# Attention with layer norm in one core's stream: value products in one block, input casts on ScalarE, another order in the first group

## Chip, cores, metric

One core of one Trainium2 chip. The metric is device time in microseconds (us) from launch to end, median of several runs. The profile is one execution taken by the hardware profiler; times inside it count from its first instruction. A few names are used throughout: TensorE (PE in the rows; PEld is its weight load), VectorE (DVE), ScalarE (ACT), GpSimd (POOL), SyncE (SP), SBUF and PSUM.

## What is computed

Graph attention with a residual and a layer norm, in fp32, over 64 graphs of 128 nodes with 384 features and 12 heads of 32:

```python
q, k, v = x @ Wq.T, x @ Wk.T, x @ Wv.T + bv            # each split in 12 heads of 32
a = einsum('bnhd,bmhd->bhnm', q, k) * 384**-0.5 + adj[:, None]
a = softmax(where(all(a == 0, -1, keepdims), -inf, a)); a = nan_to_num(a)
o = einsum('bhnm,bmhd->bnhd', a, v).reshape(64, 128, 384) @ Wo.T + bo
out = layernorm(x + o, eps=1e-5)
```

## The kernel before

**Tiles.** Four graphs make a group; there are 16 groups. The 384 features are three chunks of 128, and a chunk holds four heads. A unit is one chunk of one graph: four heads of 128x128 logits. A group has 12 units, u = 4 x chunk + graph. Every engine has its own instruction stream with semaphores; the order in each is written by hand. Group 0 has a stream of its own (first_group), groups 1, 2 to 14 (a hardware loop) and 15 run `body`, and a last body ends group 15.

**Precision.** A matrix product in fp32r takes three passes: high part times high part, low times high, high times low. The high part of the transposed input, xT_hi, is a cast of xT_raw (round_xT, L545, VectorE; in group 1 first_round_xT, L387, ScalarE); the low part, xT_lo, is xT_raw minus xT_hi, on GpSimd (L289). The value products' result gets the same split: round_oT (L381, ScalarE) and low_oT (L531, VectorE).

**One group on TensorE.** Six projections project_qk(g, i) (L775, nine matmuls of 512 columns each; i even makes keys of chunk i / 2, odd makes queries), copied to SBUF by ScalarE (copy_qk, L363). scores(g, c) (L814, 32 matmuls of 32x128) writes four PSUM banks, ps_scores. VectorE adds the adjacency and takes the row minimum (minus_logits, L489), ScalarE exponentiates (exp_unit, L353), VectorE makes row scales (absolute_max, L498; scale_of_rows, L516; first_scale_of_rows, L520, the same in four small instructions), GpSimd scales the probabilities (L283). TensorE transposes them into the ps_scores banks again (L829), ScalarE copies them to probs_T (copy_probs_T, L371; three in the first group on VectorE, L552), a ring of 8 units. values(g, c) (L837, 32 matmuls of 128x32) needs probs_T, project_v (L794) and project_out (L803) are the v and output projections, VectorE adds the biases and the residual.

**The order in a body.** Step s of body g runs values of what value_chunks (L166) lists, scores(g, s), first_half (L856), transposes and second_half (L881):

- s = 0: values (g-1, 0) and (g-1, 1), scores(g, 0), project_qk 2 and 3, transposes (g-1, 2), project_qk 4 and 5
- s = 1: values (g-1, 2), scores(g, 1), project_v 0 to 2, transposes (g, 0), project_v 3, project_out(g-1, 0)
- s = 2: scores(g, 2), project_out(g-1, 1 to 3), transposes (g, 1), project_qk(g+1, 0) and (g+1, 1)

scores(g, c) begins with a wait for both copies of its chunk:

```python
            def scores(g, c, prev):
                pe.wait_ge(qk_copied, at(g, 2 * NC, 2 * c + 1))
```

In step s = 2 ScalarE runs exp_unit 8 and 9, four copies of transposed probabilities, exp_unit 10, copy_qk(g+1, 0), exp_unit 11, copy_qk(g+1, 1) (L443 to L457). Projections, v and output take turns in three PSUM banks (QK_BANK, V_BANK, OUT_BANK, L90 to L92); ps_oT takes value products and the fourth output. VectorE's body is L696 to L757, its first group L642 to L694; GpSimd's are L300 to L332. SP loads the next xT after both parts of this one are made (L220 to L222).

Of the kernel before, what the change touches and what calls it, by code (L numbers as in the profile page):

```python
# [17 lines left out]
def graph_attention(nc, x, xT, adj, wqT, wkT, wvT, woT, bv, bo, out):  # L18
# [9 lines left out]
    SCALE = float(HID) ** -0.5  # L28
    A_RING, E_RING, PT_RING = 4, 12, 8
    WARM_UP, FILL = 10, 3  # L30
# [3 lines left out]
    with ctx:  # L34
# [55 lines left out]
        QK_BANK = (0, 1, 0, 1, 2, 0)  # L90
        V_BANK = (1, 2, 0, 1)
        OUT_BANK = (2, 0, 1, 2)  # L92

# [64 lines left out]
        def oT_bank(g, c):  # L158

            return ps_proj[2] if c == 1 and not known(g, 0) and not known(g, GROUPS - 1) else ps_oT  # L160

        def out_bank(b, nxt):

            return ps_oT if b == 3 and nxt else ps_proj[OUT_BANK[b]]

        def value_chunks(g, s, prev2, prev, cur):  # L166

            if s == 0:
                return [(g - 1, 0), (g - 1, 1)] if prev2 and cur else [(g - 1, 1)] if prev else []
            if s == 1:  # L170
                return [(g - 1, 2)] if prev else []
            return []
# [170 lines left out]
        def _(act):  # L343
# [27 lines left out]
            def copy_probs_T(g, u):  # L371
                act.wait_ge(transposed, at(g, UNITS, u))
                if u == 0 and not known(g, 0):

                    act.wait_ge(values_done, at(g - 1, STEPS, STEPS - 1))
                if u == 2 * GB:
                    act.wait_ge(values_done, at(g, STEPS, 0))
                nc.scalar.copy(probs_T[:, u % PT_RING].rearrange("p h n -> p (h n)"), ps_scores[u % GB][:]) \  # L378
                    .then_inc(probs_T_done, 1)
# [6 lines left out]

            def first_round_xT(kc):  # L387
                if kc == 0:
                    act.wait_ge(xT_loaded, 16)

                    act.wait_ge(v_product, GB)
                nc.scalar.copy(xT_hi[:, kc], xT_raw[:, kc]).then_inc(xT_hi_done, 1)  # L392

            def first_group():
# [19 lines left out]
                copy_probs_T(0, 3)  # L414
                exp_unit(0, 2 * GB - 1, False)

                for kc in range(NC):
                    first_round_xT(kc)
                round_oT(0, 0, first=True)
# [10 lines left out]
            def body(g, prev2, prev, cur, nxt):  # L430
                for s in range(STEPS):
# [30 lines left out]
        def _(dve):  # L462
# [74 lines left out]
            def v_copy(g, b):  # L537
                dve.wait_ge(v_product, at(g, GB, b))
                if b == 0 and known(g, 0):
                    dve.wait_ge(rows_loaded, 32)  # L540
                if b == 0 and not known(g, 0):
                    dve.wait_ge(values_done, at(g - 1, STEPS, STEPS - 1))
                nc.vector.tensor_tensor(v[:, b], ps_proj[V_BANK[b]][:, 0:HID], bv_rows[:], ALU.add).then_inc(v_done, 1)  # L543

            def round_xT(g, kc):  # L545
                if kc == 0:
                    dve.wait_ge(xT_loaded, g * 16)

                    dve.wait_ge(v_product, at(g - 1, GB, GB - 1))
                nc.vector.tensor_copy(xT_hi[:, kc], xT_raw[:, kc]).then_inc(xT_hi_done, 1)  # L550

# [34 lines left out]
            def last_layer_norms(g):  # L586
                banks = ps_proj + ps_scores[0:1]
                for b0 in (0, 2):
                    for b in (b0, b0 + 1):
                        last_residual(g, b, banks[b])  # L590
                    for b in (b0, b0 + 1):
# [50 lines left out]
            def first_group():  # L642
# [44 lines left out]
                minus_logits(0, 2 * GB + 3)  # L687
                low_oT(0, 0)
# [7 lines left out]
            def body(g, prev2, prev, cur, nxt):  # L696
# [3 lines left out]
                for s in range(STEPS):  # L700
# [60 lines left out]
        def _(pe):  # L761
# [32 lines left out]
            def project_v(g, b):  # L794
                nodes = slice(b * N, (b + 1) * N)
                parts = ((xT_hi, w_hi["v"]), (xT_lo, w_hi["v"]), (xT_hi, w_lo["v"]))
                for n, (x_part, w_part) in enumerate(parts):
                    for kc in range(NC):
                        last = pe.matmul(ps_proj[V_BANK[b]][:, 0:HID], x_part[:, kc, nodes], w_part[:, kc],  # L799
                                         start=(n == 0 and kc == 0), stop=(n == 2 and kc == NC - 1))  # L800
# [36 lines left out]
            def values(g, c, very_first):  # L837
                pe.wait_ge(probs_T_done, at(g, UNITS, GB * c + GB - 1))
                if c == 0:
                    pe.wait_ge(v_done, at(g, GB, GB - 1))  # L840
                pair = c < 2 and not known(g, 0) and not known(g, GROUPS - 1)
                if pair:

                    pe.wait_ge(y_done, at(g - 1, GB, GB - 1))
                elif c == 2 and not known(g, 0) and not known(g, GROUPS - 1):
                    pe.wait_ge(oT_lo_done, at(g, STEPS, 0))
                elif not very_first:
                    pe.wait_ge(oT_lo_done, at(g, STEPS, c - 1))
                for b in range(GB):
# [5 lines left out]

            def first_half(g, s, nxt, outs=(1, 2, 3)):  # L856

# [5 lines left out]
                if s == 1:  # L863
                    for b in range(3):
                        pe.wait_ge(qk_copied, at(g, 2 * NC, 3 + b))
                        project_v(g, b)
                if s == 2:
                    for b in outs:
                        if b < 3:
                            pe.wait_ge(v_done, at(g, GB, b + 1))  # L870
                        elif nxt:
# [9 lines left out]
            def second_half(g, s, prev2, nxt):  # L881
                if s == 0:
                    pe.wait_ge(qk_copied, at(g, 2 * NC, 2))
                    if prev2:

                        pe.wait_ge(oT_lo_done, at(g - 1, STEPS, 1))
                    project_qk(g, 4)
                    pe.wait_ge(qk_copied, at(g, 2 * NC, 3))
                    project_qk(g, 5)
                if s == 1:  # L890
                    pe.wait_ge(v_done, at(g, GB, 0))
                    project_v(g, 3)
                    if nxt:
                        pe.wait_ge(v_done, at(g, GB, 1))
                        pe.wait_ge(w_lo_done["o"], 1)
                        pe.wait_ge(oT_lo_done, at(g - 1, STEPS, NC - 1))
                        project_out(g - 1, 0, out_bank(0, nxt))
                if s == 2 and nxt:
                    for i in range(2):
                        pe.wait_ge(y_done, at(g - 1, GB, 1 + i))  # L900
                        project_qk(g + 1, i)

            def last_out(g, c, graphs):

                pe.wait_ge(oT_lo_done, at(g, STEPS, c))
                for b in graphs:
                    if c == 0:
                        pe.wait_ge(y_done, at(g - 1, GB, b + 1))
                    project_out(g, b, ps_proj[b], (c,))

# [52 lines left out]
            def body(g, prev2, prev, cur, nxt):  # L963
                if not cur:
# [5 lines left out]
                    last_out(last, 2, range(3))  # L970
                    project_out(last, 3, ps_scores[0])
                    return
                for s in range(STEPS):
                    if not nxt and s == 2:
                        scores(g, 2, prev)
                        values(g, 0, very_first=False)
                        first_half(g, 2, nxt, outs=(0, 1))
                        pe.wait_ge(logits_done, at(g, UNITS, UNITS - 1))
                        transposes(g, 1)
                        first_half(g, 2, nxt, outs=(2,))  # L980
                        values(g, 1, very_first=False)
                        first_half(g, 2, nxt, outs=(3,))
# [4 lines left out]
                    first_half(g, s, nxt)  # L987
                    pe.wait_ge(logits_done, at(g, UNITS, GB * s + GB - 1))
# [35 lines left out]
```

## Time and profile before

| | us |
|---|---|
| median of 3 runs | 614.04 (613.88 to 614.13) |
| the profiled execution | 613.79 |
| its span, first to last instruction | 611.9 |
| TensorE busy | 601.7 |
| VectorE busy | 556.9 |
| ScalarE busy | 475.7 |
| GpSimd busy | 374.0 |

Busy times are sums over the whole span; the bound of one stage is read from the chain of waits and from the stretch itself. Matmuls overlap, so the start of one to the start of the next is what a matmul costs, not its duration. A row's bracket is the idle time just before it on that engine, with what released it.

### The profile page before, as it was taken

How to read it: one execution, taken by the hardware profiler on the slowest of the kernel's cores; microseconds unless marked ns; L12 is line 12 of the kernel's file. 1: busy time of each engine (PE TensorE's matmuls, PEld its weight loads, DVE VectorE, ACT ScalarE, POOL GpSimd, SP SyncE). 2: the span in 40 equal slices, each digit the busy share in tenths (PEclk: the TensorE clock that was granted, in tenths of full speed). 3: DMA queues.
4: the chain of work that ended last, by engine and by line, in shares of the span. 5: the costliest groups of instructions: out<-in, count | busy, mean ns of one | idle time of the engine just before them, and what ended most of it. 6: DMA issues, size and time to landing. Idle time of an engine off the chain costs nothing.

```text
span 611.9 us, 19112 instructions
## 1 busy us (share of the span) xinstructions
PE 601.7 (98%) x5882; PEld 532.3 (87%) x5882; DVE 556.9 (91%) x2559; ACT 475.7 (78%) x1878; POOL 374.0 (61%) x393
## 2 busy tenths in 40 slices
PE   9989999999999999999999999999999999999995
PEld 7868989899898988989889898998989889898895
DVE  5887999999899999999999999998999999999997
ACT  3988886788778878787788867887788787877891
POOL 3675765746657466573757647466574765737752
PEclk9999999999999999999999999999999999999998
DMA  8220121312203131031310313122031310313102
GB/s 262 109 71 2 24 110 42 121 51 79 93 0 120 51 120 52 0 120 51 120 51 15 114 42 120 51 73 98 0 120 51 120 51 0 120 51 104 53 2 104
DMA packets 30695, 44.99 MB, mean 74 GB/s; under 512 B 1232, under 2 KB 28368, under 8 KB 30672
## 3 DMA queue, kind: packets, MB, share of 16 engines
q1 hardware_dynamic: 30672, 44.70, 21.5%
q8 instruction: 12, 0.20, 0.1%
q14 instruction: 11, 0.09, 0.0%
HBM read 32.11 MB, written 12.58 MB: 73 GB/s over the span
## 4 chain that ended last, share of the span: by engine, by line
PE 92%; DVE 4%; ACT 2%; issue 0%; DMA 0%; POOLq 0%; POOL 0%; SPq 0%; DVEq 0%
PE ps_proj L789 30%; PE ps_proj L799 16%; PE ps_scores L834 14%; PE ps_proj L809 13%; PE ps_scores L825 8%; PE ps_oT L852 5%; PE ps_oT L809 4%; PE ps_proj L852 2%; DVE neg_logits L492 2%; ACT probs L359 1%; DVE abs_max L500 0%; DMA xT_raw<-in_xT 0%; DVE row_scale L513 0%; DVE v L543 0%; PE ps_proj L771 0%
## 5 line engine op out<-in xcount | busy, mean ns | idle before, releaser
L359 ACT ACTIVATE probs<-neg_logits,neg_max 128x128 f32<-128x128 f32 x768 | 299.4, 399 | 81.1 <-DVE neg_max L492 81.1
L286 POOL TENSOR_TENSOR probs<-probs,row_scale 128x512 f32<-128x512 f32 x192 | 203.9, 1066 | 213.7 <-DVE row_scale L513 213.4
L492 DVE CUSTOM_DVE_ANT_0 neg_logits<-ps_scores,neg_adj 128x128 f32<-128x128 f32 x768 | 166.0, 286 | 1.3 <-PE ps_scores L825 1.3
L359 ACT ACTIVATION_READ_ACCUMULATOR probs<-neg_logits,neg_max 128x1 f32 x768 | 150.8, 196 | 0.0
L500 DVE TENSOR_REDUCE abs_max<-neg_logits 128x4 f32<-128x512 f32 x192 | 126.2, 676 | 0.0
L378 ACT COPY probs_T<-ps_scores 128x512 f32<-128x512 f32 x189 | 96.8, 596 | 23.0 <-PE ps_scores L834 22.9
L834 PE MATMUL ps_scores<-ident,probs 128*128 128x128 f32 x768 | 91.8, 273 | 1.7 <-DVE neg_max L492 1.7
L834 PEld LDWEIGHTS ps_scores<-ident,probs 128*128 128x128 f32 x768 | 86.4, 141 | 5.8 <-DVE neg_max L492 2.6
L492 DVE DVE_READ_ACCUMULATOR2_ANT neg_max<- 128x1 f32 x768 | 63.8, 83 | 0.1
L276 POOL TENSOR_TENSOR x_rows<-x_rows,bo_rows 128x384 f32<-128x384 f32 x60 | 59.0, 1016 | 0.0
L291 POOL TENSOR_TENSOR xT_lo<-xT_raw,xT_hi 128x512 fp32r<-128x512 f32 x45 | 57.1, 1300 | 0.0
L825 PEld LDWEIGHTS ps_scores<-k_sb,q_sb 32*128 32x128 f32 x1536 | 47.2, 186 | 10.9 <-issue 10.0
L825 PE MATMUL ps_scores<-k_sb,q_sb 32*128 32x128 f32 x1536 | 56.3, 283 | 0.1
L513 DVE SCALAR_TENSOR_TENSOR row_scale<-abs_max,inv_sum 128x4 f32<-128x4 f32 x190 | 45.8, 241 | 7.0
L809 PE MATMUL ps_proj<-wo_hi,oT_hi 128*128 128x384 f32 x147 | 51.4, 350 | 0.0
L809 PE MATMUL ps_proj<-wo_hi,oT_lo 128*128 128x384 f32 x147 | 49.5, 337 | 0.0
L809 PE MATMUL ps_proj<-wo_lo,oT_hi 128*128 128x384 f32 x147 | 49.5, 337 | 0.0
L583 DVE TENSOR_SCALAR y<-y,mean_var,inv_std 128x384 f32<-128x384 f32 x60 | 46.1, 826 | 1.1 <-POOL inv_std L332 1.1
L799 PE MATMUL ps_proj<-wv_hi,xT_hi 128*128 128x384 f32 x192 | 46.8, 352 | 0.0
L533 DVE TENSOR_TENSOR oT_lo<-ps_oT,oT_hi 128x512 fp32r<-128x512 f32 x34 | 23.5, 691 | 25.1 <-ACT oT_hi L385 25.1
L789 PE MATMUL ps_proj<-xT_hi,wk_hi 128*128 128x512 f32 x141 | 44.3, 422 | 0.6 <-ACT xT_hi L392 0.5
L799 PE MATMUL ps_proj<-wv_hi,xT_lo 128*128 128x384 f32 x192 | 43.9, 337 | 0.0
(95 smaller groups left out, 1104.9 us busy)
## 6 DMA issues: line engine op xcount, KB each, us to landing
xT_raw<-in_xT SPq DMA_DIRECT2D x15, 768.0 KB, 5.7
x_rows<-in_x SPq DMA_DIRECT2D x15, 768.0 KB, 4.7
out<-y SPq DMA_DIRECT2D x15, 768.0 KB, 3.6
adj_raw<-in_adj SPq DMA_DIRECT2D x16, 256.0 KB, 3.7
xT_raw<-in_xT SPq DMA_DIRECT2D x3, 256.0 KB, 4.2
x_last<-in_x SPq DMA_DIRECT2D x1, 768.0 KB, 6.3
out<-y_last SPq DMA_DIRECT2D x4, 192.0 KB, 2.0
wv_raw<-in_wvT SPq DMA_DIRECT2D x1, 576.0 KB, 7.4
```

The costliest lines, as they stand in the source:

```text
L276: nc.gpsimd.tensor_tensor(x_rows[:, b], x_rows[:, b], bo_rows[:], ALU.add).then_inc(bo_added, 1)
L286: nc.gpsimd.tensor_tensor(e, e, row_scale[:, u % E_RING].unsqueeze(2).to_broadcast([P, HC, N]), ALU.mult).then_inc(probs_scaled, 1)
L291: nc.gpsimd.tensor_tensor(xT_lo[:, kc], xT_raw[:, kc], xT_hi[:, kc].bitcast(F32), ALU.subtract).then_inc(xT_lo_done, 1)
L359: last = nc.scalar.activation(probs[:, r, h], neg_logits[:, u % A_RING, h], ACT.Exp, scale=-1.0, bias=neg_max[:, r, h:h + 1], accum_out=ex ...
L378: nc.scalar.copy(probs_T[:, u % PT_RING].rearrange("p h n -> p (h n)"), ps_scores[u % GB][:]) \
L492: last = nc.vector.tensor_tensor_reduce(out=neg_logits[:, u % A_RING, h], in0=ps_scores[h][:, b * N:(b + 1) * N], in1=neg_adj[:, b], scale ...
L500: nc.vector.tensor_reduce(abs_max[:, u % E_RING], neg_logits[:, u % A_RING], AX_X, ALU.max, apply_absolute_value=True).then_inc(abs_done, 1)
L789: last = pe.matmul(ps_proj[QK_BANK[i]][:], parts[n][0][:, kc, cols], parts[n][1][:, kc], start=(n == 0 and kc == 0), stop=(n == 2 and kc = ...
L799: last = pe.matmul(ps_proj[V_BANK[b]][:, 0:HID], x_part[:, kc, nodes], w_part[:, kc], start=(n == 0 and kc == 0), stop=(n == 2 and kc == N ...
L809: last = pe.matmul(bank[:, 0:HID], o_part[:, oT_slot(g, kc), nodes], w_part[:, kc], start=(kc == 0 and n == 0), stop=(kc == NC - 1 and n = ...
L825: last = pe.matmul(ps_scores[h][:, nodes], q_sb[head, c, nodes], k_sb[head, c, nodes], start=True, stop=True)
L834: last = pe.transpose(ps_scores[b][:, h * N:(h + 1) * N], probs[:, u % E_RING, h], ident[:])
```

## The change

What it does, part by part:

- In groups 2 to 15 value_chunks lists nothing at s = 0 and all three chunks of the group before at s = 1; ScalarE's round_oT and VectorE's low_oT follow the same list. Group 1's body and the last one keep theirs.
- The ring of probs_T grows to 12 units; copy_probs_T waits for the values of the same chunk a group earlier.
- The PSUM banks of v, output and value products rotate, with the waits that go with it: project_v(g, 0) waits for the last copy of a projection, (g, 1) and (g, 2) for low_oT of chunks 1 and 2.
- round_xT runs on ScalarE in every body, after exp_unit 7; in the first group ahead of exp_unit 7 rather than behind it.
- In VectorE's first group row scales, maxima and logits are interleaved in another order.

```diff
-    A_RING, E_RING, PT_RING = 4, 12, 8
+    A_RING, E_RING, PT_RING = 4, 12, 12
-        V_BANK = (1, 2, 0, 1)
-        OUT_BANK = (2, 0, 1, 2)
+        FIRST_V_BANK, V_BANK = (1, 2, 0, 1), (0, 2, 1, 2)
+        OUT_BANK = (0, 1, 2, 0)
...
-            return ps_proj[2] if c == 1 and not known(g, 0) and not known(g, GROUPS - 1) else ps_oT
+            return ps_oT if c == 0 or one_by_one(g) else ps_proj[3 - c]
+
+        def one_by_one(g):
+            return known(g, 0) or known(g, GROUPS - 1)
...
         def value_chunks(g, s, prev2, prev, cur):
 
+            block = prev2 and cur
             if s == 0:
-                return [(g - 1, 0), (g - 1, 1)] if prev2 and cur else [(g - 1, 1)] if prev else []
+                return [(g - 1, 1)] if prev and not block else []
             if s == 1:
-                return [(g - 1, 2)] if prev else []
+                return [(g - 1, c) for c in range(STEPS)] if block else [(g - 1, 2)] if prev else []
             return []
...
-                if u == 0 and not known(g, 0):
-
-                    act.wait_ge(values_done, at(g - 1, STEPS, STEPS - 1))
-                if u == 2 * GB:
-                    act.wait_ge(values_done, at(g, STEPS, 0))
+                if u % GB == 0 and not known(g, 0):
+
+                    act.wait_ge(values_done, at(g - 1, STEPS, u // GB))
...
-            def first_round_xT(kc):
+            def round_xT(g, kc):
                 if kc == 0:
-                    act.wait_ge(xT_loaded, 16)
-
-                    act.wait_ge(v_product, GB)
+                    act.wait_ge(xT_loaded, g * 16)
+
+                    act.wait_ge(v_product, at(g - 1, GB, GB - 1))
                 nc.scalar.copy(xT_hi[:, kc], xT_raw[:, kc]).then_inc(xT_hi_done, 1)
...
                 copy_probs_T(0, 2)
                 copy_probs_T(0, 3)
+
+                for kc in range(NC):
+                    round_xT(1, kc)
                 exp_unit(0, 2 * GB - 1, False)
-
-                for kc in range(NC):
-                    first_round_xT(kc)
...
                         exp_unit(g, GB * s + 3, prev)
                         if s == 0:
                             copy_qk(g, 5)
+                        if s == 1 and nxt:
+                            for kc in range(NC):
+                                round_xT(g + 1, kc)
...
-                for u in range(1, GB):
+                for u in (1, 2):
                     absolute_max(0, u)
                     scale_of_rows(0, u)
+                absolute_max(0, 3)
 
                 logits_waits(0, 1)
-                for u in range(GB, 2 * GB):
-                    minus_logits(0, u)
+                minus_logits(0, GB)
+                minus_logits(0, GB + 1)
+                scale_of_rows(0, 3)
+                minus_logits(0, GB + 2)
+                minus_logits(0, GB + 3)
...
                 scale_of_rows(0, GB + 1)
+                absolute_max(0, GB + 2)
                 v_copy(0, 3)
-                absolute_max(0, GB + 2)
-                scale_of_rows(0, GB + 2)
+                first_scale_of_rows(GB + 2)
+                absolute_max(0, GB + 3)
 
                 logits_waits(0, 2)
                 minus_logits(0, 2 * GB)
                 minus_logits(0, 2 * GB + 1)
-                absolute_max(0, GB + 3)
+                minus_logits(0, 2 * GB + 2)
+
+                dve.wait_ge(exp_done, 2 * GB)
+                dve.wait_ge(abs_done, 2 * GB)
+                minus_logits(0, 2 * GB + 3)
                 first_scale_of_rows(GB + 3)
-                minus_logits(0, 2 * GB + 2)
-                minus_logits(0, 2 * GB + 3)
...
-                    if nxt and cur and s == 1:
-                        for kc in range(NC):
-                            round_xT(g + 1, kc)
...
-                if c == 2:
-
-                    pe.wait_ge(probs_T_done, at(g, UNITS, GB - 1))
+                if c == 2 or prev:
+
+                    pe.wait_ge(probs_T_done, at(g, UNITS, GB * (c - 1) - 1))
...
+                elif c == 0:
 
                     pe.wait_ge(y_done, at(g - 1, GB, GB - 1))
+                else:
+
+                    pe.wait_ge(qk_copied, at(g + 1, 2 * NC, 5 - c))
...
                 if s == 1:
-                    for b in range(3):
-                        pe.wait_ge(qk_copied, at(g, 2 * NC, 3 + b))
+                    pe.wait_ge(qk_copied, at(g, 2 * NC, 5))
+                    project_v(g, 0)
+                    for b in (1, 2):
+                        if prev2:
+
+                            pe.wait_ge(oT_lo_done, at(g - 1, STEPS, b))
                         project_v(g, b)
...
                 if s == 0:
-                    pe.wait_ge(qk_copied, at(g, 2 * NC, 2))
-                    if prev2:
-
-                        pe.wait_ge(oT_lo_done, at(g - 1, STEPS, 1))
-                    project_qk(g, 4)
-                    pe.wait_ge(qk_copied, at(g, 2 * NC, 3))
+                    if prev2:
+
+                        pe.wait_ge(y_done, at(g - 2, GB, 2))
+                    project_qk(g, 4)
+                    pe.wait_ge(qk_copied, at(g, 2 * NC, 2))
                     project_qk(g, 5)
```

## Rows read from the trace of the kernel before

**Rows 1.** the page: busy us (share) xinstructions, and shares of the chain that ended last

```profile
PE 601.7 (98%) x5882; PEld 532.3 (87%) x5882; DVE 556.9 (91%) x2559; ACT 475.7 (78%) x1878; POOL 374.0 (61%) x393
...
PE 92%; DVE 4%; ACT 2%; issue 0%; DMA 0%; POOLq 0%; POOL 0%; SPq 0%; DVEq 0%
```

**Rows 2.** the chain in order of time: start us, us, what

```profile
80.58 4.39 PE ps_proj L789 x18
...
563.72 4.38 PE ps_proj L789 x18
```

**Rows 3.** busy of PE, PEld, DVE, ACT, POOL in one period, then granted clock, DMA

```profile
189.00:226.16 37.16, 37.16 (x367) 33.03 (x366) 34.56 (x160) 29.40 (x118) 23.09 (x24) 1.00 0.21 68
```

**Rows 4.** timeline, PE, group boundary: start us, us, engine line op out<-in xcount [idle before <-releaser]

```profile
188.21 0.87 PE L789 MATMUL ps_proj<-xT_lo,wq_hi 128*128 128x512 f32 x3
189.01 1.08 PE L852 MATMUL ps_oT<-probs_T,v 128*32 128x128 f32 x32
189.90 1.06 PE L852 MATMUL ps_proj<-probs_T,v 128*32 128x128 f32 x32
190.89 1.17 PE L825 MATMUL ps_scores<-k_sb,q_sb 32*128 32x128 f32 x32
```

**Rows 5.** timeline, ACT, same boundary

```profile
189.12 0.58 ACT L369 COPY q_sb<-ps_proj 128x512 f32<-128x512 f32 x1
```

**Rows 6.** timeline of the first group, 29 to 41 us

```profile
29.03 0.68 DVE L554 COPY probs_T<-ps_scores 128x512 f32<-128x512 f32 x1
...
29.97 1.17 PE L825 MATMUL ps_scores<-k_sb,q_sb 32*128 32x128 f32 x32
...
31.00 1.67 ACT L392 CAST xT_hi<-xT_raw 128x512 fp32r<-128x512 f32 x3
...
32.82 0.47 PE L789 MATMUL ps_proj<-xT_hi,wk_hi 128*128 128x512 f32 x1 [0.54 <-ACT xT_hi L392]
...
39.45 0.94 PE L789 MATMUL ps_proj<-xT_lo,wq_hi 128*128 128x512 f32 x3
...
39.73 0.69 DVE L554 COPY probs_T<-ps_scores 128x512 f32<-128x512 f32 x1 [0.58 <-PE ps_scores L834]
...
40.48 0.81 PEld L852 LDWEIGHTS ps_oT<-probs_T,v 128*32 128x32 f32 x32 [0.52 <-DVE probs_T L554]
```

**Rows 7.** timeline, PE, values and scores of step 1

```profile
202.33 1.08 PE L852 MATMUL ps_oT<-probs_T,v 128*32 128x128 f32 x32
203.34 1.17 PE L825 MATMUL ps_scores<-k_sb,q_sb 32*128 32x128 f32 x32
```

**Rows 8.** timeline, ACT, steps 1 and 2

```profile
202.97 0.58 ACT L369 COPY q_sb<-ps_proj 128x512 f32<-128x512 f32 x1
...
217.04 0.40 ACT L359 ACTIVATE probs<-neg_logits,neg_max 128x128 f32<-128x128 f32 x1 [2.05 <-DVE neg_max L492]
...
220.78 2.06 ACT L378 COPY probs_T<-ps_scores 128x512 f32<-128x512 f32 x4 [0.54 <-PE ps_scores L834]
```

**Rows 9.** timeline, DVE, steps 0 and 1

```profile
191.65 0.69 DVE L533 TENSOR_TENSOR oT_lo<-ps_proj,oT_hi 128x512 fp32r<-128x512 f32 x1
...
204.78 0.28 DVE L492 CUSTOM_DVE_ANT_0 neg_logits<-ps_scores,neg_adj 128x128 f32<-128x128 f32 x1
```

**Rows 10.** groups of instructions: count | busy us, mean ns | idle before

```profile
L500 DVE TENSOR_REDUCE abs_max<-neg_logits 128x4 f32<-128x512 f32 x192 | 126.2, 676 | 0.0
...
L550 DVE CAST xT_hi<-xT_raw 128x512 fp32r<-128x512 f32 x42 | 27.2, 702 | 0.1
```

**Rows 11.** timeline of the first group, 35 to 38 us

```profile
35.41 0.58 DVE L527 TENSOR_SCALAR row_scale<-abs_max,inv_sum 128x1 f32<-128x1 f32 x4
...
35.46 2.04 POOL L286 TENSOR_TENSOR probs<-probs,row_scale 128x512 f32<-128x512 f32 x2
...
37.73 0.98 PE L834 MATMUL ps_scores<-ident,probs 128*128 128x128 f32 x7 [1.17 <-DVE neg_max L492]
```

More of the change, by code:

```diff
@@ L158, in oT_bank, with v_bank, last_out_bank @@
         def oT_bank(g, c):
-            return ps_proj[2] if c == 1 and not known(g, 0) and not known(g, GROUPS - 1) else ps_oT
+            return ps_oT if c == 0 or one_by_one(g) else ps_proj[3 - c]
+        def one_by_one(g):
+            return known(g, 0) or known(g, GROUPS - 1)
+        def v_bank(g, b):
+            return ps_proj[(FIRST_V_BANK if known(g, 0) else V_BANK)[b]]
         def out_bank(b, nxt):
             return ps_oT if b == 3 and nxt else ps_proj[OUT_BANK[b]]
+        def last_out_bank(b):
+            return ps_proj[OUT_BANK[b + 1]] if b < 3 else ps_scores[0]
         def value_chunks(g, s, prev2, prev, cur):
+            block = prev2 and cur
             if s == 0:
-                return [(g - 1, 0), (g - 1, 1)] if prev2 and cur else [(g - 1, 1)] if prev else []
+                return [(g - 1, 1)] if prev and not block else []
             if s == 1:
-                return [(g - 1, 2)] if prev else []
+                return [(g - 1, c) for c in range(STEPS)] if block else [(g - 1, 2)] if prev else []
             return []
@@ L542, in v_copy @@
                     dve.wait_ge(values_done, at(g - 1, STEPS, STEPS - 1))
[L543 to L550, printed above, removed]
+                nc.vector.tensor_tensor(v[:, b], v_bank(g, b)[:, 0:HID], bv_rows[:], ALU.add).then_inc(v_done, 1)
             def first_probs_T(u):
@@ L586, in last_layer_norms @@
             def last_layer_norms(g):
-                banks = ps_proj + ps_scores[0:1]
                 for b0 in (0, 2):
                     for b in (b0, b0 + 1):
-                        last_residual(g, b, banks[b])
+                        last_residual(g, b, last_out_bank(b))
                     for b in (b0, b0 + 1):
@@ L798, in project_v @@
                     for kc in range(NC):
-                        last = pe.matmul(ps_proj[V_BANK[b]][:, 0:HID], x_part[:, kc, nodes], w_part[:, kc],
+                        last = pe.matmul(v_bank(g, b)[:, 0:HID], x_part[:, kc, nodes], w_part[:, kc],
                                          start=(n == 0 and kc == 0), stop=(n == 2 and kc == NC - 1))
@@ L840, in values @@
                     pe.wait_ge(v_done, at(g, GB, GB - 1))
-                pair = c < 2 and not known(g, 0) and not known(g, GROUPS - 1)
-                if pair:
+                if one_by_one(g):
+                    if not very_first:
+                        pe.wait_ge(oT_lo_done, at(g, STEPS, c - 1))
+                elif c == 0:
                     pe.wait_ge(y_done, at(g - 1, GB, GB - 1))
[L845 to L848, printed above, removed]
+                else:
+                    pe.wait_ge(qk_copied, at(g + 1, 2 * NC, 5 - c))
                 for b in range(GB):
@@ L854, in values, with first_half @@
                 last.then_inc(values_done, 1)
-            def first_half(g, s, nxt, outs=(1, 2, 3)):
+            def first_half(g, s, prev2, nxt, outs=(1, 2, 3)):
                 if s == 0:
@@ L869, in first_half @@
                         if b < 3:
-                            pe.wait_ge(v_done, at(g, GB, b + 1))
+                            pe.wait_ge(v_done, at(g, GB, (0, 2, 3)[b]))
                         elif nxt:
@@ L882, in second_half @@
                 if s == 0:
+                    if prev2:
+                        pe.wait_ge(y_done, at(g - 2, GB, 2))
+                    project_qk(g, 4)
                     pe.wait_ge(qk_copied, at(g, 2 * NC, 2))
-                    if prev2:
-                        pe.wait_ge(oT_lo_done, at(g - 1, STEPS, 1))
-                    project_qk(g, 4)
-                    pe.wait_ge(qk_copied, at(g, 2 * NC, 3))
                     project_qk(g, 5)
                 if s == 1:
-                    pe.wait_ge(v_done, at(g, GB, 0))
+                    pe.wait_ge(v_done, at(g, GB, 1))
                     project_v(g, 3)
                     if nxt:
-                        pe.wait_ge(v_done, at(g, GB, 1))
+                        pe.wait_ge(v_done, at(g, GB, 0))
                         pe.wait_ge(w_lo_done["o"], 1)
@@ L899, in second_half @@
                     for i in range(2):
-                        pe.wait_ge(y_done, at(g - 1, GB, 1 + i))
+                        pe.wait_ge(y_done, at(g - 1, GB, i))
                         project_qk(g + 1, i)
@@ L908, in last_out @@
                         pe.wait_ge(y_done, at(g - 1, GB, b + 1))
-                    project_out(g, b, ps_proj[b], (c,))
+                    project_out(g, b, last_out_bank(b), (c,))
             def first_group():
@@ L970, in body @@
                     last_out(last, 2, range(3))
-                    project_out(last, 3, ps_scores[0])
+                    project_out(last, 3, last_out_bank(3))
                     return
@@ L976, in body @@
                         values(g, 0, very_first=False)
-                        first_half(g, 2, nxt, outs=(0, 1))
+                        first_half(g, 2, prev2, nxt, outs=(0, 1))
                         pe.wait_ge(logits_done, at(g, UNITS, UNITS - 1))
                         transposes(g, 1)
-                        first_half(g, 2, nxt, outs=(2,))
+                        first_half(g, 2, prev2, nxt, outs=(2,))
                         values(g, 1, very_first=False)
-                        first_half(g, 2, nxt, outs=(3,))
+                        first_half(g, 2, prev2, nxt, outs=(3,))
                         return
@@ L986, in body @@
                     scores(g, s, prev)
-                    first_half(g, s, nxt)
+                    first_half(g, s, prev2, nxt)
                     pe.wait_ge(logits_done, at(g, UNITS, GB * s + GB - 1))
```

## Prediction, made before the changed kernel was run

> **What bounds the kernel now.** The page comes first. TensorE is busy for 98% of the span, VectorE for 91%, and 92% of the chain that ended last is TensorE [rows 1]. A share can hide a stage with another limit, so one group is read next. In the chain in order of time the projections ahead of chunk 2's transposes stand at 80.58 in group 2 and at 563.72 in group 15: 483.14 / 13 = 37.16 us a group [rows 2]. In the window 189.00 to 226.16, one such period, TensorE is busy for 37.16 of 37.16 us, VectorE for 34.56, ScalarE for 29.40 [rows 3]. So in the middle of the kernel two things count: how long TensorE's own stream is, and whether a wait puts a hole in it. Time given back to VectorE is worth nothing there unless TensorE waits for it.
>
> The boundary of two groups matters most. project_qk(g, 1), issued at the end of the body of group g - 1, has its last three matmuls at 188.21 + 0.87 = 189.08. The value products of chunks 0 and 1 follow at 189.01 and 189.90, and scores(g, 0) at 190.89 [rows 4]. These scores read the q that ScalarE copies out of PSUM, from 189.12 to 189.70 [rows 5]; the copy cannot start before its product has ended. What is to be seen: two value products, 1.88 us long, stand between the product and the scores that need its copy, and cover it.
>
> **The change, part by part.** *TensorE's order in groups 2 to 15 (14 times).* The value products of chunks 0 and 1 leave the boundary and join chunk 2's, behind the six projections. scores(g, 0) then follows project_qk(g, 1) directly, and its first wait is for that projection's copy. TensorE could go on at 189.01 and has to wait until 189.70, and for the signal. No row shows scores waiting for this copy with TensorE idle, so the signal's cost is bounded by waits nearby: VectorE's copy ends at 39.73 + 0.69 = 40.42 and TensorE's load starts at 40.48, 0.06; ScalarE's casts end at 31.00 + 1.67 = 32.67 and the matmul starts at 32.82, 0.15; VectorE's copy ends at 29.03 + 0.68 = 29.71 and the scores start at 29.97, 0.26, part of it a drain [rows 6]. I take 0.10, between the first two, which wait with the array idle as here. The hole is 0.69 + 0.10 = 0.79 us, at the ends 0.75 and 0.95.
>
> *One switch fewer.* From one value product to the next it is 0.89 us (189.01 to 189.90), from a value product to scores 0.99 (189.90 to 190.89) and 1.01 (202.33 to 203.34) [rows 4, 7]. A group has two of the latter now and will have one: 0.11 saved, 0.10 to 0.12. Switches from a projection into values or scores are three a group before and after. Net 0.79 - 0.11 = 0.68 us a group; 14 x 0.68 = 9.5 us, and the period 37.84.
>
> *The other waits of the new order.* scores(g, 0) also waits for the copies of chunk 1's transposed probabilities: done at 220.78 + 2.06 = 222.84, some 4 us before the boundary at 226.16 [rows 8]. Chunk 1's product in the block takes bank 2 and waits for the copy of the fifth projection. ScalarE does that copy one exponential unit and a copy (2.0 us) ahead of the sixth's, which ended at 203.55; so 201.5, against 203.2 for the second product of a block that begins at 202.33 [rows 7, 8]. project_v(g, 0) now waits for the sixth's copy, and the block puts it 1.8 us later than before: covered. project_v(g, 1) and (g, 2) wait for low_oT of chunks 1 and 2. At the boundary this took from 189.90, the product's start, to 191.65 + 0.69 = 192.34: 2.44 us [rows 4, 9]. In the block chunk 1's product starts 1.9 ahead of the scores and project_v(g, 1) 2.8 behind their start, 4.7 us for 2.44; chunk 2 has more. VectorE now does three subtractions ahead of chunk 1's logits, which started at 204.78, 1.44 behind the scores [rows 7, 9]; by the same lag chunk 2's subtraction ends 2.44 - 1.01 = 1.43 behind them, so nothing moves. The transposes that wait for those logits come behind three v projections, as before. Ahead of chunk 0's logits VectorE loses its two subtractions, which only adds room.
>
> *ScalarE rounds every input.* Three casts a group (42, 702 ns each) leave VectorE [rows 10]; the first group's three took ScalarE 1.67 us [rows 6]. They go behind chunk 1's exponentials, where ScalarE idles 2.05 us until 217.04, and it idles 0.54 again before the copies at 220.78 [rows 8]. 0.38 us are left of the first gap, so the copies start on time. Cost nothing; with that cover gone, a us of ScalarE's lateness costs a us in each group, since its chain from 220.78 ends in the very copy of q. GpSimd's three subtractions for the low part stand behind its scaling of unit 7, which waits for the next scores, so they do not wait for the casts; the third pass that reads them comes behind three output projections and a block of transposes. SP's load of the next xT waits for them as before and has most of a group to land. No transfer is added or moved.
>
> *The first group.* TensorE waits 0.54 us for the rounded input (32.82), 1.17 for logits before the second transposes (37.73), 0.52 at the value product at 40.48 [rows 6, 11]. Their sum, 2.2, is the upper bound of the gain; nothing is the lower, if the waits only change place. Step by step: the casts now need only the last v product, not the exponential unit that ended as they began at 31.00, and are done near 31.6. v_copy(0, 3) has another maximum (0.68) ahead of it; I estimate that two thirds of it are won back by the second logits, which no longer wait for unit 3's exponentials, so the value product comes 0.2 later: 0.4 gained in place of 0.54. VectorE then has, from about 31.3, unit 6's scales (0.75, the four at 35.41 with their reciprocal), unit 7's maximum (0.68) and four units of logits (two fill 35.99 to 37.67, so 0.84 each, 3.4): logits are ready near 36.1, not 37.67. What is late next is unit 7's row scale, now behind all of them, near 36.85. GpSimd's scaling takes 1.02 (two in 2.04 from 35.46, so 37.50 before) and ends near 37.9. The last of the four transposes waits for it and ends the block near 38.35; it was 39.45 [rows 6, 10, 11]. Gain 1.1 us. The copies and the value product behind it follow from those ends on all engines, so I carry the 1.1 through.
>
> *Ring of 12, banks, last group.* They add no instruction, and the last group's order stays. Nothing.
>
> **Sum.** The profiled execution took 613.79 around its span of 611.9. 613.79 + 9.5 - 1.1 = 622.2; the median of the runs, 614.04, is 0.25 higher, so I say 622.4.
>
> **Rivals.** (1) *Faster, no hole.* Were the copy of q done when TensorE gets there, what is left is 14 x 0.11 + 1.1 = 2.6 us: 611.4. It decides at the boundary, where the copy's end would have to be at 189.01 and not 189.70. For it: ScalarE gets no work ahead of that copy. Against it: a copy of 0.58 us cannot end sooner than 0.58 after a product that ends at 189.08 [rows 4, 5]. Chance 0.05. The Trainium skill (Perfetto Trace Analysis, Optimizing Scalar/DVE Operations) says that handing work to ScalarE may pay where VectorE is saturated; by it the 14 x 2.1 us of casts could come back. The window shows VectorE 2.6 us short of full in each period and TensorE never idle [rows 3].
> (2) *ScalarE late.* The casts cost more than the 2.59 us of ScalarE's two gaps, and the rest delays the copy of q. At 1.03 us a cast it is 0.5 late, + 7: 629.4. For it: the chain from 220.78 to that copy has no gap. Against: 1.67 for three [rows 6, 8]. Chance 0.06. The Trainium skill (ScalarE: Activation LUTs, Rules for kernel authors) tells us to keep simple element-wise operations on VectorE; for these 128x512 casts the trace has 702 ns on VectorE and 0.56 from one to the next on ScalarE, which does not bear it out [rows 6, 10].
> (3) *No change.* A hole of 0.2 us, if scores could begin on a part of the copy, would be paid by the gains: 14 x 0.09 - 1.1, 614.2. One semaphore stands for the whole copy. Chance 0.02.
>
> **How the numbers follow.** The forecast has 0.87, the three rivals the rest. Its ends: 14 x (0.75 - 0.12) - 2.2 = + 6.6, 620.6; 14 x (0.95 - 0.10) - 0 = + 11.9, 625.9. I take 620.0 to 626.0, a little lower at the bottom because VectorE's relief could also help behind the first group. The other cases, 0.13, lie outside. About 0.2%, 1.2 us, is what a measurement of this kernel can tell from no change: slower by more 0.87 + 0.06 = 0.93, within it 0.02, faster by more 0.05.
>
> **What would show it.** A new row in the waits: TensorE's scores for ScalarE's copy of q, 14 times, 10 to 11 us in all. A period of 37.84; one value block of 2.8 us; 45 casts of the input on ScalarE; the wait for the rounded input gone and that of 1.17 at most a tenth. I am wrong if the period stays near 37.05 (no hole), passes 38.1 with the copy of q starting late (rival 2), or if the first group ends where it did.

## The result, and the profile after

The changed kernel takes 623.37 us, the median of 5 runs (623.00 to 623.89), against 613.93 (613.46 to 614.13) for the kernel before: a ratio of 1.0152, interval 1.0141 to 1.0163, so 9.4 us or 1.5% slower. The span of the profiled execution grew from 611.9 to 621.6, by 9.7 us.

The page of the changed kernel, busy times and then the shares of the chain that ended last:

```profile
PE 600.9 (97%) x5882; PEld 533.8 (86%) x5882; DVE 531.1 (85%) x2520; ACT 498.1 (80%) x1920; POOL 370.7 (60%) x393
...
PE 78%; ACT 13%; DVE 3%; issue 3%; POOL 1%; DMA 0%; ACTq 0%; POOLq 0%; SPq 0%; DVEq 0%
...
L401 ACT CAST xT_hi<-xT_raw 128x512 fp32r<-128x512 f32 x45 | 24.9, 622 | 0.4 <-PE ps_proj L807 0.4
```

TensorE does the same work (600.9 us for 601.7) in a longer span, and the chain, 92% TensorE before, now has 13% of ScalarE [rows 1]. The last line is from the groups of instructions: all 45 casts of the input are on ScalarE.

Waits of the changed kernel: engine line waited for, us in total, times, longest:

```profile
ACT probs L370 <- DVE neg_max L504: 65.1, 30, 2.9
DVE row_scale L525 <- PE ps_scores L833: 31.7, 28, 2.1
...
PE ps_scores L833 <- ACT q_sb L380: 12.0, 14, 0.9
```

The third line is the new one: 14 times, in groups 2 to 15, TensorE stands still until ScalarE has copied q, for 0.86 to 0.91 us in groups 2 to 14 and for 0.68 in group 15. The waits above it are of engines that are not the bound. VectorE has 25.8 us less work in a span that is 9.7 longer and stands idle for the rest, in part in the second line: a wait before its row scales.

The chain in order of time, the projections ahead of chunk 2's transposes in groups 2 and 15:

```profile
78.21 4.39 PE ps_proj L797 x18
...
571.71 4.40 PE ps_proj L797 x18
```

(571.71 - 78.21) / 13 = 37.96 us a group on average, 0.80 more than before [rows 2]; the time of one group is called the period below. 14 x 0.80 = 11.2 us lost in the groups, less 1.5 us won ahead of them (below), is the 9.7 us of the span.

Timeline of the changed kernel, TensorE and then ScalarE, the boundary of two groups and step s = 1 (start us, us, engine line op, xcount, [idle before <- releaser]):

```profile
189.20 0.86 PE L797 MATMUL ps_proj<-xT_lo,wq_hi 128*128 128x512 f32 x3
...
190.93 1.17 PE L833 MATMUL ps_scores<-k_sb,q_sb 32*128 32x128 f32 x32 [0.86 <-ACT q_sb L380]
...
196.34 1.91 PE L842 MATMUL ps_scores<-ident,probs 128*128 128x128 f32 x16
...
202.38 1.08 PE L861 MATMUL ps_oT<-probs_T,v 128*32 128x128 f32 x32
203.28 1.93 PE L861 MATMUL ps_proj<-probs_T,v 128*32 128x128 f32 x64
205.14 1.17 PE L833 MATMUL ps_scores<-k_sb,q_sb 32*128 32x128 f32 x32
...
228.90 1.18 PE L833 MATMUL ps_scores<-k_sb,q_sb 32*128 32x128 f32 x32 [0.86 <-ACT q_sb L380]
...
190.12 0.57 ACT L380 COPY q_sb<-ps_proj 128x512 f32<-128x512 f32 x1
...
216.68 1.66 ACT L401 CAST xT_hi<-xT_raw 128x512 fp32r<-128x512 f32 x3
218.33 0.40 ACT L370 ACTIVATE probs<-neg_logits,neg_max 128x128 f32<-128x128 f32 x1
...
222.57 2.05 ACT L387 COPY probs_T<-ps_scores 128x512 f32<-128x512 f32 x4 [1.05 <-PE ps_scores L842]
```

Three readings. The projection ends at 189.20 + 0.86 = 190.06, its copy runs from 190.12 to 190.69, and the scores start at 190.93, one period ahead of those at 228.90. From the copy's end to the scores it is 0.24 us here, 0.24 to 0.29 in groups 2 to 14, and 0.06 in group 15 (rows in the last section). The value block takes 205.14 - 202.38 = 2.76 us, where the three products took 0.89 + 0.99 + 1.01 = 2.89 in two places [rows 4, 7]: 0.13 saved. And ScalarE's casts fit: they fill its gap, and the copies of transposed probabilities behind them still find it idle, for 1.05 us.

The first group of the changed kernel, TensorE, to hold against [rows 6, 11]:

```profile
31.45 1.08 PE L861 MATMUL ps_oT<-probs_T,v 128*32 128x128 f32 x32 [0.29 <-DVE v L555]
...
36.06 1.49 PE L842 MATMUL ps_scores<-ident,probs 128*128 128x128 f32 x12
37.84 0.66 PE L842 MATMUL ps_scores<-ident,probs 128*128 128x128 f32 x4 [0.29 <-POOL probs L297]
38.25 0.94 PE L797 MATMUL ps_proj<-xT_lo,wq_hi 128*128 128x512 f32 x3
39.28 1.08 PE L861 MATMUL ps_oT<-probs_T,v 128*32 128x128 f32 x32
...
46.12 1.09 PE L842 MATMUL ps_scores<-ident,probs 128*128 128x128 f32 x8 [0.26 <-DVE neg_max L504]
```

and the kernel before at the last of these places, the transposes of group 1's first step:

```profile
47.59 1.64 PE L834 MATMUL ps_scores<-ident,probs 128*128 128x128 f32 x13 [0.53 <-DVE neg_max L492]
```

The transposes no longer wait 1.17 us for logits, only 0.29 for the last row scale; the projection behind them starts at 38.25 and not 39.45, the value product at 39.28 and not 40.48. Group 1's transposes start at 46.12 and not 47.59, so 1.47 us is won by then.

### The profile page after: what moved, and what is told of

Its sections match the earlier page's. It is cut to its first block, busy times and chain, and to the rows that moved or that the text cites. A ratio compares the mean times of both kernels' runs of the same rounds, so it can differ in the third digit from the quotient of the medians.

```text
span 621.6 us, 19116 instructions
## 1 busy us (share of the span) xinstructions
PE 600.9 (97%) x5882; PEld 533.8 (86%) x5882; DVE 531.1 (85%) x2520; ACT 498.1 (80%) x1920; POOL 370.7 (60%) x393
## 4 chain that ended last, share of the span: by engine, by line
PE 78%; ACT 13%; DVE 3%; issue 3%; POOL 1%; DMA 0%; ACTq 0%; POOLq 0%; SPq 0%; DVEq 0%
PE ps_proj L797 20%; PE ps_proj L807 16%; PE ps_proj L817 13%; PE ps_scores L842 10%; PE ps_scores L833 8%; ACT probs L370 8%; PE ps_proj L861 4%; ACT probs_T L387 4%; PE ps_oT L817 4%; PE ps_oT L861 3%; ACT q_sb L380 1%; DVE neg_logits L504 1%; POOL xT_lo L302 1%; POOL probs L297 0%; DMA xT_raw<-in_xT 0%
## 5 line engine op out<-in xcount | busy, mean ns | idle before, releaser
L297 POOL TENSOR_TENSOR probs<-probs,row_scale 128x512 f32<-128x512 f32 x192 | 200.7, 1049 | 227.2 <-DVE row_scale L525 226.1
L518 DVE RECIPROCAL inv_sum<-exp_sum 128x4 f32<-128x4 f32 x192 | 32.7, 170 | 22.5 <-ACT probs L370 22.4
```

The costliest lines, as they stand in the source:

```text
L297: nc.gpsimd.tensor_tensor(e, e, row_scale[:, u % E_RING].unsqueeze(2).to_broadcast([P, HC, N]), ALU.mult).then_inc(probs_scaled, 1)
```

## The experiments

Two theories stood against each other. **Hole**: the loss is TensorE's wait for the copy of q, because no product stands between it and its scores; only the block makes it. **Late**: ScalarE, with 42 casts more, comes too late to that copy. The kernels ran in three batches, each on a chip of its own and beside the kernel before, whose median was 614.17 in the first (e1 to e4), 614.02 in the second (e5, e6, e8 and e9) and 614.26 in the third. The changed kernel ran in none of them; differences to it are read from its own runs and trace.

**e1: the block alone.** The changed kernel with round_xT(g + 1) back on VectorE in groups 2 to 15, and the first group's order as before on both engines.

```diff
-                        if s == 1 and nxt:
-                            for kc in range(NC):
-                                round_xT(g + 1, kc)
...
```

> The kernel before with the value block alone (ring of 12, banks and their waits); VectorE casts the input as before and the first group keeps its order. Hole theory (the boundary's wait for the copy of q is the whole loss, 0.94 us a group, less 0.13 for the switch): period 37.96, 613.9 + 14 x 0.8 = 625.1 us, waits for the copy 12.0 us in 14. Late theory (the loss comes from ScalarE, which has the casts now): the hole is smaller without the casts, under 0.6 each, and the time under 621.

624.94 us, ratio 1.017 (1.0155 to 1.0186), +10.8; period 37.96 and the same wait, 12.0 us in 14. The late theory has no casts left to be late by, and the whole loss is there: the changed kernel loses 9.4 us and has won 1.5 in the first group, 10.9 without it.

**e2: the casts alone** (kernel before, casts of groups 2 to 15 on ScalarE, the diff of e1 the other way).

> The kernel before with the casts of groups 2 to 15 on ScalarE, nothing else. Hole theory: the casts (1.67 us) fit in ScalarE's idle of 2.05 us, TensorE's period stays 37.16, 613.9 within 0.5. Late theory: ScalarE comes late to its copies, period 37.3 or more, 616 or more.

614.27, ratio 1.0000 (0.9991 to 1.0009), period 37.17. Nothing is lost, and nothing won.

**e3: the first group alone** (kernel before, with the new order on ScalarE and VectorE), **e8** (of it ScalarE's order only) and **e9** (VectorE's only).

> The kernel before with the first group's order alone, on ScalarE and on VectorE. Hole theory: it gains what the changed kernel's trace shows at group 1 (its fifth projection at 48.09 in place of 49.56), 1.5 us: 612.4. If the first group only moves its waits and the gain in the changed kernel came from elsewhere, 613.9.

> The kernel before with the first group's casts ahead of exponential unit 7, VectorE's order as before. The wait of 0.54 us goes, but the logits before the second transposes still come at 37.67: the wait of 1.17 grows by as much. 613.9, no gain. If the two waits add up, 613.4.

> The kernel before with the first group's order on VectorE alone. The end of the second transposes is set by unit 7's scaling near 37.8 in either order of the casts, so this alone gives the whole 1.5 us: 612.4. If both are needed, 613 or more.

e3: 612.68, ratio 0.9973 (0.9961 to 0.9984), -1.5. e8: 614.13, 1.0002 (0.9993 to 1.0011). e9: 612.78, 0.9976 (0.9965 to 0.9986), -1.2. TensorE's waits in e8, then in e9:

```profile
PE ps_scores L834 <- DVE neg_max L492: 1.7, 2, 1.2
```

```profile
PE ps_proj L796 <- ACT xT_hi L392: 0.4, 1, 0.4
PE ps_oT L859 <- DVE v L543: 0.3, 1, 0.3
PE ps_scores L841 <- DVE neg_max L492: 0.3, 1, 0.3
```

In e8 the wait for the rounded input is gone, one of 0.2 us for its low part is new, and the logits behind them are waited for as before. In e9 the wait for the rounded input is still there and the gain is too. VectorE's order makes the gain; earlier casts only bring TensorE sooner to the next wait.

**e4: all but the block.**

> All of the change but the value block: casts on ScalarE, the first group's order; values as before. Hole theory: the sum of the two runs above, 612.4, faster than both kernels. Late theory: 615 or more.

612.58, ratio 0.9972 (0.9962 to 0.9983), -1.6; period 37.16.

**e5: one product back as a cover.** Values of chunk 0 return ahead of scores(g, 0); chunks 1 and 2 stay in the block.

```diff
-                return [(g - 1, 1)] if prev and not block else []
+                return [(g - 1, 0)] if block else [(g - 1, 1)] if prev else []
             if s == 1:
-                return [(g - 1, c) for c in range(STEPS)] if block else [(g - 1, 2)] if prev else []
+                return [(g - 1, c) for c in (1, 2)] if block else [(g - 1, 2)] if prev else []
```

> The changed kernel with chunk 0's value product put back ahead of scores(g, 0); chunks 1 and 2 stay in the block. Hole theory: one value product (0.98 us with its switch) covers the hole of 0.94, nothing is left of it, the saved switch is lost again: period 37.16, 612.4 us. Late theory, or a loss in the block or its banks: 618 or more.

612.34 (611.79 to 612.74), ratio 0.9973 (0.9963 to 0.9983). The boundary of e5 on TensorE and, last, ScalarE:

```profile
186.35 0.86 PE L797 MATMUL ps_proj<-xT_lo,wq_hi 128*128 128x512 f32 x3
187.15 1.08 PE L861 MATMUL ps_oT<-probs_T,v 128*32 128x128 f32 x32
188.16 1.17 PE L833 MATMUL ps_scores<-k_sb,q_sb 32*128 32x128 f32 x32
...
187.26 0.58 ACT L380 COPY q_sb<-ps_proj 128x512 f32<-128x512 f32 x1
```

One value product, 1.01 us from its start to that of the scores, covers a copy that ends 0.69 after it began. The period is 37.17, as with two products at the boundary.

**e13: the copy of q made twice**, so that it ends about 0.6 us later and nothing else changes.

```diff
+                if i == 1 and not known(g, 0) and not known(g, 1):
+                    nc.scalar.copy(q_sb[:, c], ps_proj[QK_BANK[i]][:]).then_inc(q_twice, 1)
+                    act.wait_ge(q_twice, g - 1)
...
```

> The changed kernel in which ScalarE makes the copy of q at the boundary twice, one after the other, and TensorE waits for the second. Hole theory: the hole grows by the copy's time, 0.6 us a group, 1.5 in all: 623.4 + 8.4 = 631.8. If something else ended the wait, 625 or less.

631.85, ratio 1.0286 (1.0268 to 1.0303); the wait is 20.5 us in 14, the period 38.56. A copy that ends 0.62 us later (193.66, where the single one ends at 193.04) makes each group 0.60 longer: nearly all of the delay reaches TensorE, so that copy is what ends its wait.

**e7: the copy of q ahead of exponential unit 11.** Should ScalarE be late, this takes its last work away from in front of the copy.

```diff
+                        if s == 2 and nxt:
+                            copy_qk(g + 1, 1)
                         exp_unit(g, GB * s + 3, prev)
```

> The changed kernel with ScalarE's copy of q (project_qk(g+1, 1)) ahead of exponential unit 11 and not behind it. Hole theory: the copy cannot start before its product ends, so with nothing ahead of it the hole stays 0.9 us: 623.4, within 1. Late theory: ScalarE's exponentials ahead of the copy make the hole, so it shrinks and the time falls to 618 or less.

628.99, ratio 1.0242 (1.0225 to 1.0259): slower than the changed kernel by 5.6. Timeline of e7, ScalarE's copy, then TensorE:

```profile
191.30 0.58 ACT L380 COPY q_sb<-ps_proj 128x512 f32<-128x512 f32 x1 [1.44 <-PE ps_proj L797]
...
192.12 1.17 PE L833 MATMUL ps_scores<-k_sb,q_sb 32*128 32x128 f32 x32 [0.86 <-ACT q_sb L380]
...
197.93 1.96 PE L842 MATMUL ps_scores<-ident,probs 128*128 128x128 f32 x16 [0.24 <-DVE neg_max L504]
```

ScalarE stands idle for 1.44 us in wait of the product, and the hole is 0.86 all the same: the late theory falls once more. It falls by little room, though. The copy starts 0.90 us after the start of the projection's last three matmuls here, and 0.92 after it in the changed kernel (190.12 - 189.20), where it follows the exponentials without idle time. ScalarE was thus 0.02 us late at most, and had nothing to spare. The expectation, 623.4 within 1, missed all the same. What neither theory had is the second wait. Unit 11's exponentials come behind that idle time, and the logits that chunk 2's transposes wait for come later. From the scores to the transposes it is 197.93 - 192.12 = 5.81 us, against 196.34 - 190.93 = 5.41 in the changed kernel: 0.40 of the 0.41 us by which the period grew (38.37). The bracket shows only 0.24 of it, since idle time is counted from the modelled end of the last matmul.

**e6: another cover.** TensorE does project_qk(g, 2) ahead of scores(g, 0), then 3, 4, the transposes and 5; ScalarE copies projection 4 ahead of exponential unit 2.

```diff
+                    if s == 0 and prev2:
+                        pe.wait_ge(qk_copied, at(g, 2 * NC, 0))
+                        project_qk(g, 2)
+                        scores(g, 0, prev)
...
```

> The changed kernel, whole block kept, but TensorE's step 0 in groups 2 to 15 runs project_qk 2, scores, project_qk 3 and 4, transposes, project_qk 5, and ScalarE copies projection 4 ahead of exponential unit 2. Hole theory: a projection of 2.1 us covers the copy of q, the switch stays saved: period 37.03, 613.9 - 14 x 0.13 - 1.5 = 610.6 us, faster than all. If the later scores make the transposes or the block wait instead, 612 to 618.

620.16, ratio 1.0101 (1.0085 to 1.0116); period 37.74. The expectation missed, 610.6 and its second case, 612 to 618, as well. TensorE's wait, then where it falls and the chain by engine:

```profile
PE ps_scores L844 <- DVE neg_max L506: 6.8, 15, 0.5
```

```profile
209.87 1.96 PE L844 MATMUL ps_scores<-ident,probs 128*128 128x128 f32 x16 [0.47 <-DVE neg_max L506]
```

```profile
PE 54%; ACT 21%; DVE 15%; issue 7%; POOL 1%; ACTq 1%; DVEq 1%; POOLq 0%
```

The wait for the copy is gone, and the transposes of the next step wait for logits instead. They start 1.16 us after the last three v matmuls (208.71) where the changed kernel has 0.52 (210.51 to 211.03): 0.64 of the 0.71 us by which the period exceeds the expected 37.03. Scores that come 2.1 us later (three times 0.70 of projection) move VectorE and ScalarE back by as much, and these two now hold 36% of the chain.

**e10 and e11: a cover of nothing.** In the changed kernel, 3 or 8 matmuls of zeros stand ahead of the wait for the copy. They add no value to any result.

```diff
+                if fill:
+                    pe.wait_ge(probs_T_done, at(g, UNITS, GB * (c - 1) - 1))
+                    pe.wait_ge(logits_done, at(g, UNITS, GB * c - 1))
+                    for _ in range(fill):
+                        pe.matmul(ps_scores[0][:, 0:N], zeros[:], zeros[:], start=True, stop=True)
...
```

> The changed kernel with three extra matmuls of zeros (0.2 us each by the first group's rows, 0.6 in all) ahead of scores(g, 0) in groups 2 to 15, in front of the wait for the copy. Their result is overwritten. Hole theory: they run in the hole and cost nothing, 623.4 within 0.6, and the listed wait for the copy shrinks to some 4 us in all. If the hole were an effect of TensorE's own order, they would add 14 x 0.6 = 8.4: 632.

> The same with eight matmuls, 1.6 us. The hole of 0.94 takes that much of them; the rest, about 0.7 to 0.8 a group, lengthens TensorE's stream: 623.4 + 10 = 633. Wait for the copy gone. If all of it were added, 646.

e11: 635.43, ratio 1.0345 (1.0327 to 1.0362), period 38.81: zeros that outlast the copy add what they take beyond it. From the start of the projection's last three matmuls to the scores it is 2.58 us (191.98 to 194.56) where the changed kernel has 1.73 (189.20 to 190.93): 0.85 a group, 11.9 us in all, some more than expected since each of the eight takes 0.235 us. e10: 621.21 (620.94 to 621.49), ratio 1.0113 (1.0096 to 1.0129), which is 2.2 us faster than the changed kernel with more work in it, and 2.5 by the difference of each to the kernel before beside it (7.0 and 9.4 us). It missed the expected 623.4 within 0.6. Timeline of e10, TensorE, then ScalarE:

```profile
189.16 0.86 PE L797 MATMUL ps_proj<-xT_lo,wq_hi 128*128 128x512 f32 x3
189.86 0.83 PE L827 MATMUL ps_scores<-zeros 128*128 128x128 f32 x6
190.70 1.17 PE L838 MATMUL ps_scores<-k_sb,q_sb 32*128 32x128 f32 x32
...
190.07 0.57 ACT L380 COPY q_sb<-ps_proj 128x512 f32<-128x512 f32 x1
```

The copy ends at 190.64 and the scores start at 190.70, 0.06 behind it, not 0.24. The period went from 37.96 to 37.78. The gain comes from groups 2 to 14: group 15 had 0.06 without the zeros and has 1.54 us from the last three matmuls to the scores in both kernels. Summed over the 13 groups it is 2.5 us.

## Why the prediction came out near

*The hole.* Its place, its cause and how often it comes were as forecast, and e1, e5, e7 and e13 show it by four different edits. Its size was one term short: the signal behind the copy, taken as 0.10 us from waits of 0.06 and 0.15, was 0.24 on average: 0.24 to 0.29 in groups 2 to 14, which a hardware loop runs, and 0.06 in group 15. The three waits it was read from all lie in the first group, outside the loop. The row of 0.26, the upper end, lies outside the loop too, and part of it was a drain. The hole, counted from where TensorE could have gone on (0.80 after the start of a projection's last three matmuls, 188.21 to 189.01 [rows 4], so 190.00 here) to 190.93, is 0.93 us, not 0.79.

*The switch.* 0.13 us saved, 0.11 forecast. 0.93 - 0.13 = 0.80, the measured growth of the period; the forecast was 0.68, so that 14 groups cost 11.2 us and not 9.5.

*The casts on ScalarE.* Costed at nothing, and e2 shows nothing beyond its interval of 0.09% in either direction. The named cover, the 2.05 us gap, holds them.

*The first group.* The sum of 1.1 us was short of 1.5 (e3; span 610.4 against 611.9). The block of transposes ended at 38.25, 0.10 sooner than forecast, which makes 1.2; the rest is a wait of group 1 that I had carried through unchanged, where TensorE waits 0.26 us for logits in place of 0.53. The 0.4 us that the casts' new place was to win came where it was forecast (the first projection starts at 32.46 for 32.82) and, as in the sum, was swallowed by the next wait: e8 shows that it is worth nothing by itself, and e9 that VectorE's order alone gives 1.2 of the 1.5; the 0.3 between e9 and e3 is less than the intervals tell apart.

*Sum.* The hole and switch were 1.7 us too low, the first group 0.4 too low as a gain: together 1.3 us of forecast error by the spans, 1.0 by the medians (623.4 for 622.4). Two of the terms erred and in part cancelled, which was luck.

*The rivals.* Rival 1 (no hole) fell with the row of 14 waits; VectorE, relieved of 26 us of work, only waits longer. VectorE was not what TensorE waited for, and 42 casts moved off it changed 614.17 to 614.27 (e2). The Trainium skill (Perfetto Trace Analysis, Optimizing Scalar/DVE Operations) says that where VectorE is saturated it may make sense to hand work to ScalarE. With VectorE busy for 34.56 of 37.16 us and TensorE never waiting for it [rows 3], this brought nothing here. Rival 2 (ScalarE late) fell by e1, e2 and e7. Rival 3 (no change) fell with the hole.

*A mean that misled.* The prediction compares 702 ns for a cast on VectorE with ScalarE's time and concludes that keeping such work on VectorE isn't borne out. The 702 is a mean of unlike durations. The lines of these casts in the kernel before and in the changed kernel (shortest/median/longest in ns):

```profile
L550 DVE CAST xT_hi<-xT_raw x42: 412/427/1264, 65.1 to 549.9; 128x512 fp32r<-128x512 f32 x42
```

```profile
L401 ACT CAST xT_hi<-xT_raw x45: 608/625/633, 30.1 to 559.5; 128x512 fp32r<-128x512 f32 x45
```

Most casts took about 427 ns on VectorE and 625 on ScalarE. The long ones fall where GpSimd scales probabilities: the three casts from 213.88 to 215.82 lie beside a scaling from 213.95 that took 1.25 us where others took 1.04. That the two slow each other is a reading of the trace; no run kept them apart. All three take 1.94 us there and 1.66 on ScalarE. The 0.56 us on ScalarE is 1.67 / 3; from the start of one cast to that of the next it is about 0.52, (1.66 - 0.62) / 2.

*The tests named.* The wait was to be 10 to 11 us and is 12.0; the period 37.84 and is 37.96, below the 38.1 that would have spoken for rival 2; block, casts and the first group's waits are as named, but for the 0.29 us that the last row scale now costs, which the step had foreseen.

## What to carry to other kernels

Between a product and the one that reads its copy TensorE needs other work of at least the copy and the signal, here 0.93 us in the loop's groups and 0.74 in group 15; gathering small products into one block, which saves 0.13, must not use up that cover. A cover is chosen by what hangs behind it: one value product cost nothing (e5), a projection pushed the scores back and made a new wait (e6), and an earlier copy made another (e7). A change of several parts is worth applying part by part: without the block (e4, 612.58) or with two thirds of it (e5, 612.34) it beats the kernel before by 0.27%, while as a whole it loses 1.5%.

## What was not expected of the hardware

Three useless matmuls in a hole made the kernel 2.2 us faster (e10). The first thought, that TensorE starts later for having stood idle, fails on the changed kernel's own group 15. Timeline, TensorE, then ScalarE:

```profile
568.99 0.87 PE L797 MATMUL ps_proj<-xT_lo,wq_hi 128*128 128x512 f32 x3
570.53 1.18 PE L833 MATMUL ps_scores<-k_sb,q_sb 32*128 32x128 f32 x32 [0.68 <-ACT q_sb L380]
...
569.90 0.57 ACT L380 COPY q_sb<-ps_proj 128x512 f32<-128x512 f32 x1
```

TensorE stood idle for 0.68 us and began its scores 0.06 after the copy's end (570.47), where it takes 0.24 to 0.29 in groups 2 to 14. The same two values are in e1, e7 and e13, and in e13 the idle time in group 15 is 1.29 us. So idle time doesn't set the 0.24. What sets group 15 apart is that groups 2 to 14 are turns of the hardware loop, in which the values of the waits are worked out from g, while group 15 is the same body outside it, with fixed values. e6 has the like at another wait, in the middle of a body: from the end of the last logits to the transposes it is 0.13 to 0.14 us in groups 2 to 14 and 0.06 in group 15. Group 15 of e6, the last of its logits on VectorE, then the transposes:

```profile
586.90 0.08 DVE L506 DVE_READ_ACCUMULATOR2_ANT neg_max<- 128x1 f32 x1
...
587.04 1.97 PE L844 MATMUL ps_scores<-ident,probs 128*128 128x128 f32 x16 [0.20 <-DVE neg_max L506]
```

What in the loop takes the time is open. Two more waits stand between the wait for the copy and the scores, one between the wait for logits and the transposes, which would fit 0.18 and 0.07 us; but in e10 the two stand there as well, after the same two ahead of the zeros, and it is 0.06 in all 14 groups. No run took a wait away or ran group 15's code in the loop. Outside the loop the value isn't one either, 0.15 after ScalarE's casts and 0.06 after VectorE's copy [rows 6]. Not tried was a cover of useful work that leaves the block of three whole, such as the fourth output projection at the boundary; what it would cost the residual and the statistics behind it is open too.
